# First three groups' dt and dt*x spread by PE products, four dt step slots and reordered loads, D*x written into the sum banks by ScalarE

### What is the reference?

```python
x_ssm = silu(causal_conv(x_ssm) + conv_b)
proj = x_ssm @ W_x.T
B_ssm, C_ssm = proj[..., :16], proj[..., 16:32]
dt = softplus(proj[..., -1:] * W_dt[:, 0] + b_dt)
A = -exp(A_log)
def step(h, inp):
    dt_t, Bt, Ct, xt = inp
    dA = exp(dt_t[..., None] * A)
    h = dA * h + (xt * dt_t)[..., None] * Bt[:, None, :]
    y = einsum('bdn,bn->bd', h, Ct)
    return (h, y)
y = scan(step) + x_ssm * D_param
y = (y * silu(z)) @ W_out.T
```

### Which lines change?

Four things are changed. In block 0, groups 0 to 2 no longer read dt and dt*x from the loads: TensorE multiplies a 0/1 matrix (rep) with the 32 rows of dts or xds that hold the tile's channels, into one of four banks (BREP), which first holds dt for dA and is then overwritten with dt*x for U; U there takes B straight from brep. The load of group 3 on stays, and the loads at the start are put in another order. Block 1's xT has a tile of its own and is loaded at the start; the products and copies of block 1 and of z come later in round 0. dt has four slots instead of three, and the loads in a round are ordered anew. From block 1 on, D*x is put into Y by a ScalarE activation in place of a TensorE product with a diagonal matrix.

```diff
+        def x_of(b):
+            return x1T[:] if b == 1 else xT_sb[:]
...
-        BROWS0, BDT0 = U[1][:], G2
+        BROWS0, BDT0 = U[1][:], U[0][:]
+        BREP = (G0, G1, G2, Y1)
...
+            return b == 0 and k < 3
+        def load_of(b, k):
...
+            return c, i % PARITIES, k == 3 if b == 0 and c == 0 else i < PARITIES
...
-                sp.dma_start(xT_sb[:], xT[:, bass.ts(b, TB)]).then_inc(s_xT, 16)
+                sp.dma_start(x_of(b), xT[:, bass.ts(b, TB)]).then_inc(s_xT1 if b == 1 else s_xT, 16)
...
+            sp.dma_start(rep_sb[:], rep).then_inc(s_rep, 16)
...
+            load_xT(1)
             sp.wait_ge(s_rows, 1)
...
+            spread_B(0, 1)
             sp.wait_ge(s_dts[0], 16 * GT)
-            spread_steps(0, 0, 0, scr_dt, dtr, s_dtr)
+            spread_steps(0, 0, 1, scr_dt, dtr, s_dtr)
             sp.wait_ge(s_xds[0], 16 * GT)
-            spread_steps(0, 0, 0, scr_xd, xdr, s_xdr)
-            spread_steps(0, 0, 1, scr_dt, dtr, s_dtr)
             spread_steps(0, 0, 1, scr_xd, xdr, s_xdr)
-            spread_B(0, 1)
-            spread_C(0, (1,))
-            sp.wait_ge(s_z, 2)
-            load_xT(1)
             sp.wait_ge(s_dt, 2)
             store_steps(0, 1, scr_dt, dts, s_dts)
             sp.wait_ge(s_xd, 2)
             store_steps(0, 1, scr_xd, xds, s_xds)
+            spread_C(0, (1,))
             sp.wait_ge(s_dts[1], 16 * GT)
             spread_steps(0, 1, 0, scr_dt, dtr, s_dtr)
             sp.wait_ge(s_xds[1], 16 * GT)
             spread_steps(0, 1, 0, scr_xd, xdr, s_xdr)
+            spread_steps(0, 1, 1, scr_dt, dtr, s_dtr)
+            spread_steps(0, 1, 1, scr_xd, xdr, s_xdr)
             sp.dma_start(w1_sb[:], w1).then_inc(s_weights, 16)
             sp.dma_start(w2_sb[:], w2).then_inc(s_weights, 16)
...
-                if scan and j > 0:
-                    sp.wait_ge(s_u, TILES * j)
-                    spread_steps(j, 1, 0, scr_xd, xdr, s_xdr)
                 if scan:
-                    sp.wait_ge(s_dA, TILES * j + 3 * GT)
-                    spread_steps(j, 1, 1, scr_dt, dtr, s_dtr)
+                    if j > 0:
+                        sp.wait_ge(s_dA, TILES * j)
+                        spread_steps(j, 1, 1, scr_dt, dtr, s_dtr)
+                        sp.wait_ge(s_u, TILES * j)
+                        spread_steps(j, 1, 0, scr_xd, xdr, s_xdr)
...
+                if scan and j > 0:
                     sp.wait_ge(s_u, TILES * j + 3 * GT)
                     spread_steps(j, 1, 1, scr_xd, xdr, s_xdr)
                 if front:
...
                     store_steps(A, 0, scr_dt, dts, s_dts)
                     sp.wait_ge(s_xd, 2 * A + 1)
                     store_steps(A, 0, scr_xd, xds, s_xds)
-                if front:
                     sp.wait_ge(s_dts[0], 16 * GT * (A + 1))
                     sp.wait_ge(s_dA, TILES * j + 4 * GT)
-                    spread_steps(A, 0, 0, scr_dt, dtr, s_dtr)
-                    sp.wait_ge(s_dt, 2 * A + 2)
-                    store_steps(A, 1, scr_dt, dts, s_dts)
+                    for e in range(PARITIES):
+                        spread_steps(A, 0, e, scr_dt, dtr, s_dtr)
+                    sp.wait_ge(s_store, 16 * NT * (A + 1))
+                    spread_B(A, 0)
                     sp.wait_ge(s_xds[0], 16 * GT * (A + 1))
                     sp.wait_ge(s_u, TILES * j + 4 * GT)
                     spread_steps(A, 0, 0, scr_xd, xdr, s_xdr)
+                    spread_C(A, (0,))
+                    sp.wait_ge(s_dt, 2 * A + 2)
+                    store_steps(A, 1, scr_dt, dts, s_dts)
                     sp.wait_ge(s_xd, 2 * A + 2)
                     store_steps(A, 1, scr_xd, xds, s_xds)
-                    sp.wait_ge(s_store, 16 * NT * (A + 1))
-                    spread_B(A, 0)
-                    spread_C(A, (0,))
-                if front:
-                    sp.wait_ge(s_dA, TILES * j + 7 * GT)
-                    spread_steps(A, 0, 1, scr_dt, dtr, s_dtr)
                     sp.wait_ge(s_u, TILES * j + 7 * GT)
                     spread_steps(A, 0, 1, scr_xd, xdr, s_xdr)
...
-                    sp.wait_ge(s_dA, TILES * A)
+                    sp.wait_ge(s_dA, TILES * j + 7 * GT)
...
             def decay(b, u):
                 k, q = divmod(u, GT)
-                c, e, fresh = load_of(k)
-                slot = slot_of(b, k)
-                if fresh and q == 0:
-                    act.wait_ge(s_dtr[slot], 16 * (group_no(b, c, e) // SLOTS + 1))
+                c, e, fresh = load_of(b, k)
+                slot = slot_of(b, k, DT_SLOTS)
+                if by_product(b, k):
+                    act.wait_ge(s_rdt, u + 1)
+                elif fresh and q == 0:
+                    act.wait_ge(s_dtr[slot], 16 * loads_up_to(b, k, DT_SLOTS))
                 if u >= DA_RING or b > 0:
                     act.wait_ge(s_h, TILES * b + u - DA_RING + 1)
-                nc.scalar.activation(halves(dA[:, u % DA_RING, :])[:, :, 1:SEQ], halves(dtr[:, slot, q, :])[:, :, 1:SEQ],
+                nc.scalar.activation(halves(dA[:, u % DA_RING, :])[:, :, 1:SEQ], halves(BREP[q] if by_product(b, k) else dtr[:, slot, q, :])[:, :, 1:SEQ],
                                      ACT.Exp, scale=negA[:, u:u + 1]).then_inc(s_dA, 1)
...
+                act.wait_ge(s_xds[c], 16 * GT * b)
...
+            def start_sum(b, c):
+                act.wait_ge(s_gate, 2 * b - 1 + c)
+                act.wait_ge(s_xs, 2 * b + 1 + c)
+                if c == 0 and b + 1 < NB:
+                    act.wait_ge(s_tap, 3 * b + 6)
+                    act.wait_ge(s_conv1, b + 2)
+                if c == 1:
+                    act.wait_ge(s_sg, 4 * b - 1)
+                    act.wait_ge(s_upc, 4 * b - 3)
+                nc.scalar.activation(Y[c][:], xs[:, b % 2, c, :], ACT.Copy, scale=chp_sb[:, c, DP:DP + 1]).then_inc(s_start, 1)
...
-            copy_z(0, 0)
-            copy_z(0, 1)
-            fill_X(0, 0)
             act.wait_ge(s_aneg, 1)
             act.wait_ge(s_zero, 3)
-            for u in range(AHEAD):
+            for u in range(2):
+                decay(0, u)
+            fill_X(0, 0)
+            for u in range(2, AHEAD):
                 decay(0, u)
             def run(j, scan, intake, front, back, tail):
...
                     if v == 3 and scan:
                         fill_X(j, 1)
-                    if v == 0 and j == 0:
+                    if v in (0, 8) and scan and j > 0:
+                        start_sum(j, (0, 8).index(v))
+                    if v == 2 and j == 0:
                         conv_first(1)
-                    if v == 2 and j == 0:
                         copy_conv(1)
+                        copy_z(0, 0)
+                    if v == 3 and j == 0:
+                        copy_z(0, 1)
                     if v == 1 and tail:
                         gelu(g2, 3, BH2, s_h2, s_g2, T, (0, 1))
-                    if v == 3 and front:
+                    if v == (3 if back else 4) and front:
                         copy_z(A, 0)
                     if v == 4 and tail:
                         gelu(g2, 3, BH2, s_h2, s_g2, T, (2, 3))
-                    if v == (1 if back else 4) and front:
+                    if v == (1 if back else 5) and front:
                         silu_conv(A, 0)
                         silu_conv(A, 1)
                         act.preload_act_table_set("natural_log_exp_and_others")
...
                         softplus(A, 1)
                     if v == 11 and intake:
                         conv_first(I)
-                    if v == 12 and back:
+                    if v == 11 and back:
                         gelu(g1, 2, BH1, s_h1, s_g1, F, (0, 1))
...
-                        c, e, fresh = load_of(k)
-                        slot = slot_of(j, k)
+                        c, e, fresh = load_of(j, k)
+                        slot = slot_of(j, k, XD_SLOTS)
                         if fresh and q == 0:
-                            dve.wait_ge(s_xdr[slot], 16 * (group_no(j, c, e) // SLOTS + 1))
-                        if v in (0, 4, 12):
+                            dve.wait_ge(s_xdr[slot], 16 * loads_up_to(j, k, XD_SLOTS))
+                        if by_product(j, k):
+                            dve.wait_ge(s_b[states_of(k)], 16)
+                        elif v == 6 and j == 0:
+                            dve.wait_ge(s_X, 2)
+                        elif v in (0, 4, 12):
                             dve.wait_ge(s_X, 3 * j + 1 + (0, 4, 12).index(v))
                         for i in range(2):
                             if v > 0 or j > 0:
                                 dve.wait_ge(s_h, TILES * j + 2 * v + i - 1)
-                            nc.vector.tensor_tensor(U[i][:], X[:], xdr[:, slot, q + i, :], ALU.mult).then_inc(s_u, 1)
+                            if by_product(j, k):
+                                dve.wait_ge(s_rxd, 2 * v + i + 1)
```

(54 more changed lines are left out.)

### Where does the old version spend its time?

How to read it: one execution, slowest core, us unless ns; L and a number is a source line. 1 busy time by engine, 2 the same in 40 slices (tenths; PEclk the granted TensorE clock), 3 DMA queues, 4 the chain that set the end, 5 groups by cost and what they waited for, 6 DMA issues and landing times.

```text
span 1135.6 us, 12707 instructions
## 1 busy us (share of the span) xinstructions
PE 998.2 (88%) x3744; PEld 427.3 (38%) x3744; DVE 999.5 (88%) x1438; ACT 894.7 (79%) x1255; POOL 859.3 (76%) x515
## 2 busy tenths in 40 slices
PE   4346699999999998998999999999999999998897
PEld 1112234343343434344343434434343433434343
DVE  1499999999999999999999999999999999999611
ACT  4386689988888887988888998888889898887331
POOL 1276786988889796877979798888979788888640
PEclk8677699999999999999999999999999999999999
DMA  4989679494959779393977949395976939395000
GB/s 114 221 232 234 133 179 212 114 242 96 244 111 231 166 170 231 80 244 84 234 160 173 227 107 245 94 250 110 219 180 164 235 94 244 81 243 124 9 10 10
DMA packets 65845, 186.01 MB, mean 164 GB/s; under 512 B 9968, under 2 KB 29424, under 8 KB 49392
## 3 DMA queue, kind: packets, MB, share of 16 engines
q1 hardware_dynamic: 65248, 184.89, 69.7%
q10 hardware_dynamic: 528, 0.32, 0.1%
HBM read 163.15 MB, written 22.02 MB: 163 GB/s over the span
## 4 chain that ended last, share of the span: by engine, by line
ACT 48%; PE 19%; DMA 17%; issue 8%; DVE 6%; SPq 1%; POOL 1%; ACTq 0%; DVEq 0%; POOLq 0%
ACT dA L422 19%; DMA dtr<-scr_dt 13%; PE G L784 5%; PE G L762 4%; ACT L491 4%; PE G L769 3%; ACT hid L491 3%; DVE hb L659 3%; DMA xdr<-scr_xd 2%; PE Y L753 2%; ACT dts L470 2%; ACT soft L470 2%; DMA xT_sb<-xT_d 2%; ACT soft L473 2%; ACT L422 2%
## 5 line engine op out<-in xcount | busy, mean ns | idle before, releaser
L357 POOL TENSOR_TENSOR pb<-hb,crep 128x1024 f32<-128x1024 f32 x256 | 603.2, 2364 | 155.4 <-DVE hb L659 147.5
L659 DVE TENSOR_TENSOR_SCAN hb<-dA,U 128x512 f32<-128x512 f32 x512 | 594.4, 1203 | 0.0
L422 ACT ACTIVATE dA<-dtr,negA 128x510 f32<-128x510 f32 x512 | 333.6, 710 | 84.9 <-DMA dtr<-scr_dt 70.5
L652 DVE TENSOR_TENSOR U<-X,xdr 128x512 f32<-128x512 f32 x512 | 326.9, 685 | 30.9 <-DMA xdr<-scr_xd 17.9
L762 PE MATMUL G<-hid,h_sb 128*128 128x512 f32 x512 | 234.5, 602 | 21.8 <-ACT g L491 21.0
L762 PE MATMUL G<-g,h_sb 128*128 128x512 f32 x512 | 234.3, 601 | 0.0
L753 PE MATMUL Y<-pb,sel_sb 128*32 128x512 f32 x1024 | 141.6, 626 | 23.6 <-POOL pb L357 23.6
L762 PEld LDWEIGHTS G<-hid,h_sb 128*128 128x128 f32 x512 | 93.5, 190 | 160.6 <-issue 124.5
L762 PEld LDWEIGHTS G<-g,h_sb 128*128 128x128 f32 x512 | 93.3, 189 | 138.3 <-issue 136.5
L399 POOL TENSOR_TENSOR hid<-hid,g 128x512 f32<-128x512 f32 x64 | 81.0, 1276 | 26.8 <-ACT g L573 26.2
L784 PE MATMUL G<-w_sb,hid 128*128 128x128 f32 x480 | 61.9, 291 | 23.6 <-ACT hid L491 23.6
(11 more groups left out here) (99 smaller groups left out, 997.8 us busy)
## 6 DMA issues: line engine op xcount, KB each, us to landing
dtr<-scr_dt SPq DMA_DIRECT2D x64, 1024.0 KB, 9.8
xdr<-scr_xd SPq DMA_DIRECT2D x64, 1024.0 KB, 12.3
brep<-scr_rows SPq DMA_DIRECT2D x32, 256.0 KB, 10.1
crep<-scr_rows SPq DMA_DIRECT2D x32, 256.0 KB, 10.5
scr_dt<-dts SPq DMA_DIRECT2D x128, 64.0 KB, 2.5
scr_xd<-xds SPq DMA_DIRECT2D x128, 64.0 KB, 3.5
xT_sb<-xT_d SPq DMA_DIRECT2D x16, 256.0 KB, 7.2
xtok_sb<-xtok_d SPq DMA_DIRECT2D x16, 256.0 KB, 10.0
```

Source lines behind the costliest of these rows:

```text
L357: nc.gpsimd.tensor_tensor(pb[:, qs:qs + 2, :], hb[:, hs:hs + 2, :], crep[:, b % 2, g:g + 1, :].to_broadcast([P, 2, TB]), ALU.mult).then_in ...
L422: nc.scalar.activation(halves(dA[:, u % DA_RING, :])[:, :, 1:SEQ], halves(dtr[:, slot, q, :])[:, :, 1:SEQ], ACT.Exp, scale=negA[:, u:u + 1 ...
L652: nc.vector.tensor_tensor(U[i][:], X[:], xdr[:, slot, q + i, :], ALU.mult).then_inc(s_u, 1)
L659: nc.vector.tensor_tensor_scan(hb[:, 2 * (v % H_PAIRS) + i, :], dA[:, u % DA_RING, :], U[i][:], 0.0, ALU.mult, ALU.add).then_inc(s_h, 1)
```

### How fast was the old version?

| | before |
|---|---|
| time, median of 3 (lowest to highest) | 1142.07 us (1138.49 to 1145.43) |
| the profiled execution's own time | 1137.36 us |
| its span | 1135.6 us |
| VectorE (DVE) busy | 999.5 us, 88% |
| TensorE (PE) busy | 998.2 us, 88% |
| ScalarE (ACT) busy | 894.7 us, 79% |
| GpSimd (POOL) busy | 859.3 us, 76% |
| one scan of a tile on DVE (L659), mean | 1203 ns |
| one U product on DVE (L652), mean | 685 ns |
| one dA activation on ACT (L422), mean | 710 ns |
| one output term of a step on POOL (L357), mean | 2364 ns |
| one 128x512 product on PE (L715), mean | 631 ns |

### What was expected?

The prediction took VectorE as setting the pace, 62.8 of 65 us busy in a steady round. From 1142 us it subtracted 11 us at the start (18 less 7) and zero net in the rounds: 1131 us, range 1120 to 1139.

### Did it help?

Faster: a run takes 3.5% less time than it did.

The changed kernel takes 1101.13 us (median of 4 runs, 1099.17 to 1102.94) against 1140.28 us for the kernel before in the same comparison: a ratio of 0.9654 with a 95% interval of 0.9609 to 0.9700, so 39 us less. The profiled execution took 1099.17 us; its span is 1097.4 us.

What follows compares the result with a forecast made beforehand.

Steps and rivals of the forecast that it cites:

- The earlier dt loads matter little, as no such wait is among the large ones: In the rounds: loading dt earlier was claimed to gain little, since no dt wait was among VectorE's large ones; no size given.
- I take zero net: In each steady round: about 1.3 us less TensorE against 1.4 us more ScalarE work, taken as no net change.
- one of the two shrink and the other grow: VectorE's waits in 830 us of rounds: 18.7 us for sums should shrink, 11.8 us for X should grow.
- Start: 11 us earlier: At the kernel's start: 18 us gained minus 7 us charged leaves 11 us.
- The first U: At the start, in block 0: first U estimated at 25 us, 10 us earlier than before.
- the wait of 8.1 us for block 1's input: At the start: VectorE's wait for block 1's xT, queued behind the spread loads, should go whole, 8.1 us.
- The 24 spreading products and the late projections: Block 0's first 12 tiles: 5 us charged for 24 products in turn, 2 us for late sums and block 1's projections.
- The bounds of 15 and 30 us: Block 0's 24 products in turn: 15 us at full clock, 0.63 us each, or 30 us at half clock.
- What shortens the start moves the end by as much: Whole kernel: VectorE sets the pace, so time saved at the start is saved at the end, unless a round grows.
- D*x on ScalarE, "zero net": Steady rounds: D*x moved to ScalarE trades about 1.3 us of TensorE for 1.4 us of ScalarE, no net change.
- The case named for a slower kernel: ScalarE's copies delay 15 rounds 1.5 us each, start keeps 6 us: 1158 us; slower by over 0.5%: chance 0.06.

### Why was the prediction wrong?

The prediction said 1131 us, within 1120 to 1139; measured were 1101.13 us, against 1140.28 us for the kernel before. The direction was right, the gain more than three times the forecast 11 us.

**The main cause of the 39 us is that the next block's loads come before ScalarE needs them.** Before, ScalarE stopped for 3.8 us in each round (49.6 us in 830) for a dt load that three slots let go only near the end of a block. With four slots and the new order of loads in the rounds, and nothing else, the kernel before went from 1139.2 to 1116.7 us, 22.4 of the 39 us; the rest is the new start, which is kept only on top of it. With that one load put back late in the changed kernel, it took 1141.7 us, and all the gain was gone. The slot is needed, by the program's order, but not enough: in the kernel before with a fourth slot, the dt load early and B's load (of which ScalarE makes X) left behind the stores, the time was 1151.6 us and ScalarE waited 66.5 us for B, which landed 9.9 us after its issue instead of 5.3; with B's load moved up too, it was 1118.0 us.

**The step that failed** is "The earlier dt loads matter little, as no such wait is among the large ones", and with it "I take zero net" for the rounds. It was read from VectorE's waits alone, since VectorE was taken as what sets the pace. Those waits (18.7 us for the sums that its gate product reads, 11.8 us for X, from 170 to 1000 us) are made by engines, and behind both stood ScalarE, late from the load: with the four slots and the new order of loads alone, both were gone. In the changed kernel VectorE's waits fell from 31.2 to 8.7 us, where the prediction had one of the two shrink and the other grow. The page before showed it in ScalarE's dA row (idle 84.9 us, of which 70.5 for the dt load) and in the chain of work (13% of the span in that load, 19% in dA). The rounds, from the first gate product (gT) of the scan to the last, measured 23.8 us less, not zero.

The Trainium skill, "Perfetto Trace Analysis", section "Optimization Strategy" (under "Identifying Performance Opportunities"), advises finding the gaps on the engine one optimises for and what blocks it, and says that a gap that repeats on it can be a sign of too few buffers. This case agrees in the second half, 3.8 us once a round for want of a fourth slot. But that gap was on ScalarE, 726.5 of 830 us busy, and not on VectorE, 796.0 of 830 us busy; one has to follow the waits on through the engines to meet it.

**"Start: 11 us earlier"**, 18 us gained less 7 us lost, was small by 3.4 us: the first gate came 14.4 us early. The first U was put at 25 us and came at 24.96. Of the wait of 8.1 us for block 1's input, which was to go whole, 2.0 us stayed. The 24 spreading products and the late projections were charged 7 us; VectorE lost 1.6 us to them up to the first gate. The bounds of 15 and 30 us for those products rest on a misreading: 0.63 us is one matmul record, and a product of this kernel is two records, as two lines of TensorE's timeline after show, one at the low clock and one at full clock:

```profile
41.59 2.08 PE L753 MATMUL G<-x1T,win_sb 128*128 128x512 f32 x2
48.45 1.02 PE L787 MATMUL Y<-xs,diagD 128*128 128x512 f32 x2
```

In turn, at the low clock, 24 such products would be some 50 us (an estimate, 24 times 2.08 us). But the spreading products overlapped: the first four, each on 32 rows of its own, took 1.6 us together, and all 24 kept TensorE busy 18.58 us. That this lies within 15 to 30 us is luck.

"What shortens the start moves the end by as much" held only on a condition. The new start alone, with three slots and the old order in the rounds, had its first gate 13.7 us early and gained 3.8 us in all; on top of the early loads it brought some 16 us (1116.7 against 1100.7 to 1101.1 us). Of the 12.2 us lost between the first gate and the last, 7.0 us are lost in the first two rounds, from the first gate of a block to that of the next: 67.4 and 67.4 us with the new start alone, 63.5 and 64.3 before. The changed kernel loses there too (67.7 and 64.6 us), but its rounds from block 5 on take 62.6 us, where they took 64.8 before. Why the early rounds are longer was not separated; the kernel with the new start alone also keeps the shift of one gelu in each round, whose part is open.

**D*x on ScalarE, "zero net"**, was right as to the changed kernel: with the product back on TensorE it took 1100.67 us. It was right by luck of the other change, since with three slots and late loads the same piece cost some 7.5 us (1142.87 against 1135.38 us, with single runs spread over 10 us and more). TensorE was relieved of 1.7 us a round, not 1.3 (801.2 us busy against 779.6 in 13 rounds), as a product is two records. The case named for a slower kernel, ScalarE's copies delaying each round, was thus real, but at some 0.5 us a round instead of 1.5, and only for a kernel that keeps the late loads.

### What carries over to other kernels?

When the busiest engine waits for other engines, follow the chain until it ends at a transfer or a full ring; the engine that stalls there may be far from the busiest, and its stall, once a round, sets the round. An extra slot pays by when it lets a load be issued: look at the issue time, the time to land and the time of use. Moving one load ahead makes those behind it land later, though they are issued at the same time, so move all that the next stage needs first, and put the stores that it does not need behind them. Gains of parts do not add: an earlier start was kept only once the rounds no longer waited for a load.

### What did the runs show of the hardware?

- TensorE was 13.92 of 15 us busy from 30 to 45 us, up to 41.6 us with the spreading products (32 rows by 512) and then with 128-row products. The granted clock was 0.50 from 22 to 43 us, the level of 1.2 GHz, and single matmul records of the spreading products took 1056 to 1217 ns, against 662 ns for the shortest at 19.8 us. Between these products stood gaps of up to 1.5 us, the last of them (0.2 us) before 38.99 us. The clock rose between 44 and 45 us and was 1.00 from 45 to 60 us. Before, with TensorE idle, 30 to 45 us showed 0.50.
- Four float32 products, each on 32 rows of its own, overlapped: their eight records ran from 19.78 to 21.34 us. One 128-row product of two records took 2.08 us at the low clock and 1.02 us at full clock.
- A store of 64 KB issued behind two loads of 1 MB lands later than behind one. In the kernel with the dt load alone moved ahead, the second half's stores of one round landed 8.3 us (dt) and 9.8 us (dt*x) after their issue, against 3.5 and 5.1 us before. The first half's, ahead of the loads, took 1.7 us before. B's load of 256 KB went from 5.3 to 9.9 us in the same way (medians of 13 rounds).
- The changed kernel has longer times to landing than the one before (xdr 15.8 against 12.3 us, crep 16.3 against 10.5) and is faster: what counts is when a load lands against its use.
